# Stacks of keys and queries issued by two queues, the residual ahead of slot 0's maxima, loads and the passage to the feed-forward part placed anew

## What was changed

The values computed are the same, only who issues what, and when, changes.

- KQ stacks: of the four DMAs of a pair SyncE issues two, and ScalarE the other two, right behind its copy of the queries in steps 1 to 6; before them it waits for that copy, for the scores of the step before and for `queries_apart`. The stack of pair 1, in step 0, stays with SyncE.
- Loads: the bias moves and weight parts 0 and 1 stand ahead of the values of pair 1 instead of behind; of the later parts one stands behind the KQ stack of a step and one at its end; the second load of x goes from step 1 to step 2. `EXPONENTS_AT` takes other slots.
- Residual: `residual(i - 3)` stands ahead of `maxes(k)` at the start of step i instead of behind the two copies of probabilities.
- Passage: `project_out(5)` moves from the last step to behind the two first hidden layers, `residual` and `stats2` of pairs 5 and 6 go behind tiles 0 and 2, their maxima and rounding to tiles 4 and 6 instead of 3 and 5; the table load of gelu goes behind one copy.

```diff
+        ROWS_AT = {4: NPAIR - 3, 6: NPAIR - 2, 9: NPAIR - 1}
...
             def stack_rows(p, par):
-                for g in range(NG):
+                for g in range(NG if p == 1 else 2):
...
                     stack_rows(i + 1, 1 - par)
+                if first:
+                    move_biases()
+                    load_part(0)
+                    load_part(1)
+                elif i < 4:
+                    load_part(2 * i + 1)
                 if not first:
                     store_inverse(i - 1)
...
-                if first:
-                    move_biases()
-                    load_part(0)
-                    load_part(1)
-                if i < 2:
-                    load_x(2 + i)
                 if i < 3:
                     load_part(2 * i + 2)
-                    load_part(2 * i + 3)
+                if i in (0, 2):
+                    load_x(2 + i // 2)
...
                     copy_proj(i + 1, 1)
+                    act.wait_ge(sm["proj_copied"], 3 * i + 5)
+                    act.wait_ge(sm["s_done"], NW * i)
+                    act.wait_ge(sm["q_apart"], 2 * i)
+                    for g in range(2, NG):
+                        act.dma_start(KQ[1 - par][32 * g:32 * g + HD, :, :, :].rearrange("p j t m -> p j (t m)"),
+                                      full_kq[:, g, :, :].rearrange("p t m -> p (t m)")).then_inc(sm["kq_stacked"], 16)
...
+                copy_early_odd(NW * i + 2)
                 if last:
                     nc.scalar.preload_act_table_set("gelu_and_others")
-                copy_early_odd(NW * i + 2)
...
-                if t in (1, 3, LAST_OUT + 2):
-                    normalise_rows(NPAIR - (3, 2, 1)[t // 2 if t < 4 else 2])
+                if t + 2 in ROWS_AT:
+                    normalise_rows(ROWS_AT[t + 2])
...
-                    power2(i - 2)
...
+                if t == 1:
+                    power2(NPAIR - 3)
                 if t == 3:
-                    round_rows(NPAIR - 3)
-                if t == 2:
                     power2(NPAIR - 2)
...
-                if t == 5:
-                    round_rows(NPAIR - 2)
                 if t == LAST_OUT + 1:
                     power2(NPAIR - 1)
-                if t == LAST_OUT + 4:
-                    round_rows(NPAIR - 1)
+                if t in ROWS_AT:
+                    round_rows(ROWS_AT[t])
...
-            EXPONENTS_AT = {(1, 0): 0, (1, 1): 1, (1, 2): 2, (1, 3): 3, (2, 2): 4, (2, 3): 5, (3, 3): 6, (4, 3): 7}
+            EXPONENTS_AT = {(1, 0): 0, (1, 1): 1, (1, 3): 2, (2, 1): 3, (2, 3): 4, (3, 3): 5, (4, 3): 6, (5, 3): 7}
...
+                if i > 2:
+                    residual(i - 3)
                 maxes(k)
...
                 if i > 2:
-                    residual(i - 3)
                     stats2(i - 3)
...
             copy_pt(2 * NW * NPAIR - 2)
-            residual(NPAIR - 3)
-            stats2(NPAIR - 3)
             copy_pt(2 * NW * NPAIR - 1)
...
                 if t == 1:
+                    residual(NPAIR - 3)
+                    stats2(NPAIR - 3)
                     invert(NPAIR - 1)
                 if t == 2:
                     residual(NPAIR - 2)
+                if t == 3:
                     stats2(NPAIR - 2)
...
-                if t in (3, 5, LAST_OUT + 4):
-                    block_maxima(NPAIR - (3, 2, 1)[t // 2 - 1 if t < 6 else 2])
-                    quantise_rest(NPAIR - (3, 2, 1)[t // 2 - 1 if t < 6 else 2])
+                if t in ROWS_AT:
+                    block_maxima(ROWS_AT[t])
+                    quantise_rest(ROWS_AT[t])
...
-                if i > 1:
-                    if i == 2:
-                        pe.wait_ge(sm["b_moved"], 48)
+                if i == 2:
+                    pe.wait_ge(sm["b_moved"], 48)
+                if i > 1 and not last:
                     project_out(i - 2)
...
             attend(NPAIR - 1, 3)
+            project_out(NPAIR - 3)
```

## What the kernel has to compute

```python
qh, kh, vh = layernorm(x) @ Wq.T + bq, ctx @ Wk.T + bk, ctx @ Wv.T + bv
# each reshaped straight to (B, 16 heads, 128, 16)
scores = where(causal, -inf, qh @ kh.T / sqrt(16))
x = x + softmax(scores) @ vh (reshaped back) @ Wp.T + bp
h = gelu(block_quant(layernorm(x)) @ block_quant(w_fc).T + b_fc)
x = x + block_quant(h) @ block_quant(w_proj).T + b_proj
```

## Baseline

| | us |
|---|---|
| runs, median of 3 | 262.01 (260.44 to 262.05) |
| profiled execution | 258.85 |
| its span, first to last instruction | 257.0 |
| busy: TensorE matmul / VectorE / ScalarE / GpSimd | 213.0 / 171.0 / 180.6 / 123.3 |
| mean granted TensorE clock | 0.966 |

### Profiler output for the unedited kernel

How to read it: one execution, slowest core, us unless ns; L and a number is a source line. 1 busy time by engine, 2 the same in 40 slices (tenths; PEclk the granted TensorE clock), 3 DMA queues, 4 the chain that set the end, 5 groups by cost and what they waited for, 6 DMA issues and landing times.

```text
span 257.0 us, 7492 instructions
## 1 busy us (share of the span) xinstructions
PE 213.0 (83%) x2704; PEld 154.5 (60%) x2712; DVE 171.0 (67%) x499; ACT 180.6 (70%) x515; POOL 123.3 (48%) x180
## 2 busy tenths in 40 slices
PE   7897798497996799799799889777979588779962
PEld 7685466375684577477576667555636355456641
DVE  3434456348567577848858558558487999999960
ACT  1345879368897489778868868669857494778952
POOL 3910323003651843764751550341145596879993
PEclk9999899769999999999999999979799999999999
DMA  6633723654396545156127227323103200110111
GB/s 199 164 94 62 156 33 79 216 122 45 96 253 83 143 93 86 39 117 100 40 66 107 37 60 110 44 57 47 43 4 46 58 27 20 41 43 24 59 43 61
DMA packets 32900, 20.69 MB, mean 81 GB/s; under 512 B 14420, under 2 KB 31328, under 8 KB 32864
## 3 DMA queue, kind: packets, MB, share of 16 engines
q1 hardware_dynamic: 30960, 18.51, 34.2%
q10 hardware_dynamic: 1904, 1.70, 2.2%
HBM read 9.45 MB, written 2.23 MB: 45 GB/s over the span
## 4 chain that ended last, share of the span: by engine, by line
PE 41%; DVE 27%; SPq 12%; DMA 7%; issue 6%; ACT 4%; POOL 2%; POOLq 0%; DVEq 0%; ACTq 0%
PE bank L1089 13%; DVE hrn L1047 7%; DVE h_amax L1032 7%; PE bank L1184 5%; PE bank L1234 4%; SPq L269 4%; PE bank L1215 4%; DMA KQ<-full_kq 4%; PE s_banks L1169 3%; PE s_banks L1156 3%; DMA w_rows<-in_L_xattn_Wq 2%; PE s_banks L1166 2%; PE bank L1188 2%; DVE probT L880 2%; DVE X L901 2%
## 5 line engine op out<-in xcount | busy, mean ns | idle before, releaser
L490 ACT ACTIVATE p_late<-s_banks,negm 128x128 f32<-128x128 f32 x128 | 48.7, 380 | 24.6 <-DVE negm L872 24.6
L870 DVE TENSOR_REDUCE negm<-s_banks 128x2 f32<-128x256 f32 x64 | 26.8, 419 | 34.9 <-PE s_banks L1166 34.7
L492 ACT ACTIVATE p_early<-s_banks,negm 128x64 f32<-128x64 f32 x128 | 42.5, 332 | 0.0
L1089 PE MATMUL bank<-cT,wT 128*128 128x256 f32 x128 | 35.4, 414 | 6.1 <-DVE X L901 6.1
L880 DVE COPY probT<-bank 128x256 f32<-128x256 f32 x64 | 26.9, 420 | 17.6 <-PE bank L1188 14.5
L771 POOL TENSOR_TENSOR hq<-hrn,h_mag 128x1024 bf16<-128x1024 f32 x16 | 30.6, 1912 | 9.3 <-DVE hrn L1047 9.3
L1184 PE MATMUL bank<-ident_f,p_late 128*128 128x128 f32 x128 | 27.4, 296 | 7.5 <-DVE probT L880 7.3
L1089 PEld LDWEIGHTS bank<-cT,wT 128*128 128x128 f32 x128 | 24.2, 203 | 11.2 <-issue 8.5
L682 POOL COPY QC<-KQ 128x256 f32<-128x256 f32 x28 | 10.0, 400 | 38.2 <-DMA KQ<-full_kq 38.2
L1184 PEld LDWEIGHTS bank<-ident_f,p_late 128*128 128x128 f32 x128 | 14.0, 144 | 19.2 <-issue 18.4
L580 ACT ACTIVATE s_banks<-s_banks 128x512 f32<-128x512 f32 x32 | 17.9, 581 | 9.6 <-PE s_banks L1347 9.1
(11 more groups left out here) (124 smaller groups left out, 487.4 us busy)
## 6 DMA issues: line engine op xcount, KB each, us to landing
KQ<-full_kq SPq DMA_DIRECT2D x28, 128.0 KB, 4.4
VS<-full_v SPq DMA_DIRECT2D x64, 32.0 KB, 2.1
oden<-oT SPq DMA_DIRECT2D x32, 64.0 KB, 2.5
rden<-dens SPq DMA_DIRECT2D x8, 256.0 KB, 3.4
out<-full_kq SPq DMA_DIRECT2D x16, 128.0 KB, 1.7
cbuf<-in_ctx SPq DMA_DIRECT2D x6, 256.0 KB, 3.6
fc_rows<-in_L_ffn_w_fc SPq DMA_DIRECT2D x4, 256.0 KB, 4.9
X<-in_x SPq DMA_DIRECT2D x2, 512.0 KB, 6.2
```

The costliest lines, as they stand in the source:

```text
L490: nc.scalar.activation(p_late[:, k // 2 % 2, g, :], s_banks[:, g, 0:P], ACT.Exp, bias=negm[:, k % 4, 0, u:u + 1])
L492: ins = nc.scalar.activation(p_early[:, k // 2 % 2, g, :], s_banks[:, g, P:P + HP], ACT.Exp, bias=negm[:, k % 4, 1, u:u + 1])
L870: V.tensor_reduce(negm[:, k % 4, 0, :], s_banks[:, g:g + 2, 0:P], axis=AX.X, op=ALU.max, negate=True)
L1089: ins = T.matmul(proj_bank(p, t)[:, c * PT:(c + 1) * PT], wT[:, t, k, c, :], src[:, k, :], start=(k == 0), stop=(k == KC - 1))
```

## Timing with the edit

The edit saved 3.1% of the run time.

The changed kernel takes 253.20 us (median of 4 runs, 251.76 to 255.25), the kernel before 261.67 beside it (4 runs, 260.44 to 262.05): a ratio of 0.969, 95% interval 0.960 to 0.978. The forecast was 248.9, with a range of 244 to 256. The profiled execution took 251.96 us, span 250.1, so 6.9 us less than the one before, where the sum had been 13.15.

A forecast was written before the change was run, and what follows sets the result against it. The prediction took TensorE to set the length of steps 2 to 6 and VectorE the end from 199 us on; its terms summed to -13.15 us, from a median of 262.0 to 248.9 us, range 244 to 256.

The forecast's parts named there:

- F: Passage from steps to tiles: hidden layer of tile 0 first, residual fills VectorE's idle time between tiles; gain 1.3 us.
- B: Steps 1 to 6: two KQ issues on ScalarE delay its exponentials and slot 3's scores; loss 3.4 us.
- C: End of step 2: TensorE's wait for step 3's KQ stacks goes; gain 2.09 us, at least 1.28.
- D: Steps 3 to 7: residual ahead of slot 0's maxima removes TensorE's waits for it; net gain 6.85 us.
- R3: Steps: VectorE's maxima or ScalarE's exponentials take over the residual's wait, 0.5 of 1.53 us gained each; 253.9 us, chance 0.15.
- R2: Step 1 keeps its hole because another load or the bias moves come late; 254.3 us, chance 0.08.
- R4: Steps 1 to 6: ScalarE's issues stand behind full queues, making the kernel slower; 264.1 us, chance 0.03.
- R1: Steps 1 to 6: both queues' KQ issues stand in line, holding ScalarE 2.54 us; 255.3 us, chance 0.12.
- A: Step 1: earlier weights and biases remove VectorE's wait and the low clock behind it; gain 5.4 us.
- E: Starts of two steps: the 0.9 us waits ahead of first scores shrink as KQ lands earlier; gain 0.9 us.
- R5: ScalarE's issues are hidden (3.4 us) and the passage gives all (1.2 us); 244.3 us, chance 0.07.

The follow-up runs named there:

- f6: e1 with the loads of weights, biases and X and VectorE's exponents at their places from before the change; 255.93 us, ratio 0.982.
- e1: The changed kernel with the passage's change undone except the gelu table load, the rest kept; 247.03 us, ratio 0.960.
- f5: e1 with all four KQ issues on SyncE again; 255.13 us, no ratio given.
- g3: The kernel before the change with only ScalarE's two KQ issues in steps 1 to 6 added; 258.25 us, ratio 1.005.
- g1: f8 with all KQ issues on SyncE again; 246.30 us, ratio 0.955.
- f7: e1 with the residual behind the copies of probabilities of slot 0 again; 255.33 us, ratio 0.984.
- e4: The changed kernel with GpSimd's power of the second normalisation ahead of the rearrangement of the values in steps 3 to 7; 247.85 us, ratio 0.964.
- g2: e1 with pair 5's projection behind the hidden layers and its residual, statistics and power in tile 1; 250.12 us, ratio 0.968.
- g4: e1 with rows of pairs 5 and 6 rounded in tiles 4 and 6, statistics and power of pair 6 in tile 3; 253.48 us, ratio 0.969.
- e2: The changed kernel with TensorE projecting pair 5 in its last step again; 252.34 us, ratio 0.972.
- f8: e1 with GpSimd's power ahead of the rearrangement of the values in steps 3 to 7; 246.25 us, ratio 0.947.
- e3: The changed kernel with two buffers for the normalised rows instead of one; 251.66 us, ratio 0.972.

## Afterwards

### Why the prediction was right and wrong

The time came out inside the range, at 253.2, 4.3 us above the forecast. The sum missed by 6.25 us in the profiled executions. One step, F, failed by 5.4; B, C and D missed too, in opposite directions, so that the rest nearly cancels. That the time lies in the range is in part this luck, and in part the width of the range: 253.2 is nearest to the times of R3 (253.9) and R2 (254.3), and neither is what happened. The prediction calls the range passed only by R4 and combinations, and 259.4 only by R4 or three others together; R1 with R2 alone would make 248.9 + 6.4 + 5.4 = 260.7.

**A, loads.** Mechanism and size as forecast: 5.38 us from first to fourth scores of step 1, 5.42 in f6. The idle time and the low clock behind it went together: from 50 to 55 us it is 0.50 before and 1.00 after.

**B, ScalarE's issues.** Size and sign failed. The step that failed is "1.47 - 0.21 - 0.74 = 0.52 us of TensorE per step". ScalarE's timeline in step 1 shows why:

```profile
49.48 1.22 ACTq L559 DMA_DIRECT2D KQ<-full_kq  x2
50.81 0.37 ACT L492 ACTIVATE p_late<-s_banks,negm 128x128 f32<-128x128 f32 x1 [1.36 <-DVE negm L877]
```

The pair takes 1.22 us and the exponentials behind it are released by VectorE's maxima at its end, so ScalarE would have waited there in any case. Slot 3 waits for ScalarE 0.23, 0.23 and 0.26 us in three of the steps, 0.7 in all, and the start of step 2 waits 0.2 more than before: 0.9 against 3.4. And the forecast followed ScalarE's queue only. What SyncE issues behind the pair counts too, the values among it. In e1, where the power stands behind the values, the pair is worth 2.5 us or more (f5); without D (g3) and with the power first (g1) it gives nothing that can be told.

**C, KQ of step 3.** The 2.09 us went in whole, not 1.28. Step 2 got only 0.8 shorter. What stands in its place is a low clock: the windows show 0.57 from 57 to 61 us, right behind the 1.22 us wait at 56.83, where the start of step 2 before had 1.00 behind a wait of 1.03.

```profile
57.00:61.00 4.00, 4.00 (x62) 2.82 (x60) 2.62 (x12) 3.61 (x12) 3.61 (x7) 0.57 0.21 43
```

**D, residual ahead.** TensorE's waits for X went, and steps 3 to 6 fell by 4.3 us. Step 7 gained nothing, at a mean clock of 0.79 where it had been 0.86. Undone on e1 the residual costs 5.7 us in steps 3 to 7 (f7). What took part of the wait's place was neither of the instructions that R3 named: it was VectorE's second normalisation behind GpSimd's power, 7.0 us where it had been 0.7. In e4, without it, steps 6 and 7 are 3.4 shorter, in part by the clock. The forecast asked what the residual waits for and not what the statistics behind it release, and on which queue.

**E, other starts.** The two waits of 0.9 us are not among TensorE's waits after the change. Step 1 begins 0.73 us earlier, but the first scores of step 0 already stand 0.82 earlier (22.36 and 23.18), ahead of the edit, and across these kernels the start of step 1 moves by 3 us (last section).

**F, the passage.** This is the step that failed: "gained is idle time only, 0 to 2.55 us" and "move no work onto the path that ends last: 0, within 1 us either way". Gained was nothing, since VectorE waits for TensorE's second transposes in either order (first h_amax at 178.12 and 178.47). Lost were 4.1 us in the tiles. VectorE's timelines after the change and in e1 add it up: 1.68 us of residual and statistics moved to where VectorE is the bound, as the prediction itself had said of that stretch; and idle time of 0.30 + 1.08 + 2.18 + 0.34 = 3.90 instead of 0.92 + 0.54 = 1.46. Sum 1.68 + 2.44 = 4.12. VectorE's other work takes the same in both, so the slow xr adds nothing by its own length (e1 has its own slow instruction, below); what it can do is hold up TensorE. Of the two halves g2 gives the 1.68; g4's 5.2 was measured behind a lower clock, and e2 shows the 2.18 at 0.77 where the clock did not fall.

**The rivals.** R1 is out: the two pairs run side by side. SyncE's and ScalarE's queues in step 5:

```profile
125.93 1.44 SPq L263 DMA_DIRECT2D KQ<-full_kq  x2
```

```profile
125.88 1.22 ACTq L559 DMA_DIRECT2D KQ<-full_kq  x2
```

The four issues are over in 1.49 us, where SyncE alone takes 2.54 for four in line. So the rule of the Trainium skill behind R1, "Perfetto Trace Analysis", section "DMA Instruction — HWDGE (DVE, Sync)", of one generator that is locked for an instruction, does not show here as a hold of ScalarE; a lock of less than the whole issue is not excluded. The rule of the Trainium skill, "DMA: Bandwidth & Descriptors", section "Issuing engines are not separate DMA queues", that only the issue time is saved, agrees with the landing, 4.4 and 4.8 us after the change and 4.4 before. R2 and R4 are out by A and by the 1.22 us. R3 came in part, by another instruction. R5's first half came (the issues hidden), its second did not.

### What to carry to other kernels

When an instruction is moved earlier, follow what it releases through every queue that stands behind it, and look there for an order that was harmless only because its input came late: here GpSimd's power stood behind a wait for a transfer. Work may leave a place where its engine is idle only if the place it goes to is not the one where that engine sets the end. A second issuing queue is worth what waits behind the first queue: the same pair of issues gave 2.5 us or more in e1 and nothing that can be told in f8, where the power no longer waits for the values.

### What the runs showed of the hardware

**VectorE beside GpSimd.** Two instructions of VectorE that read and write on-chip memory (SBUF) alone take longer beside GpSimd: after the change xr 1.70 us instead of 0.69 while GpSimd's 1.26 us normalisation ran from 198.08, and in e1 h_exp 1.74 instead of 0.18 beside a subtraction that ran from 199.09 to 201.00. In both the slow instruction ends about when GpSimd's instruction does, plus its own time or less.

```profile
198.08 1.26 POOL L716 TENSOR_TENSOR onrm<-oden,rden 128x512 f32<-128x512 f32 x1
```

```profile
199.30 1.74 DVE L165 TENSOR_SCALAR h_exp<-h_amax 128x32 int32<-128x32 int32 x1
```

```profile
199.09 1.91 POOL L778 TENSOR_TENSOR hq<-hrn,h_mag 128x1024 bf16<-128x1024 f32 x1
```

That fits the Trainium skill, "SBUF — State Buffer", section "Who interferes with whom": whichever of the two engines takes the shared ports first holds them for the whole instruction. No run here varied the overlap alone.

**The clock ahead of any edit.** Up to step 1 most of these kernels issue the same work, and still the first maxima of step 1 lie between 39.18 us (e4) and 42.34 (e3). In e4 the granted clock is 1.00 from 20 to 40 us, in e3 0.83, with 0.50 from 30 to 35:

```profile
30.00:35.00 5.00, 5.00 (x59) 0.50 0.89 133
```

A difference of 3 us between two single profiles of this kernel is therefore no evidence, unless it lies in the stretch that the edit touches and the clock there is the same.
